# Between two loops: cross products moved ahead, a thought chain on column groups, skewed batches, a query norm kept for the exponentials

## The chip, the cores and the metric

One core of one Trainium2 chip runs the whole program. The metric is the device time of one execution in microseconds. The kernel before took 1849.01 us (median of three runs, 1848.05 to 1849.95).

## The reference, cut to what matters

Two layers work on x of 4 batches, 512 tokens and 256 features, each as x + g * attention(modulated norm of x) and then x + g * feed-forward(modulated norm of x). The change lies in the first feed-forward, in the norm after it, and in the second attention:

```python
# first feed-forward ("thought"), K_STEPS = 4
x_norm = layer_norm(x, in_gamma, in_beta)
thought = x_norm[:, -1, :] @ agg_w + agg_b            # last token of each batch
for _ in range(K_STEPS):
    t = layer_norm(thought, pn_gamma, pn_beta)
    t = gelu(t @ d1_w + d1_b)                         # 256 -> 1024
    thought = thought + (t @ d2_w + d2_b)             # 1024 -> 256
broadcast = (thought @ bc_w + bc_b)[:, None, :]
gate = sigmoid(x @ gate_w + gate_b)
return layer_norm(x + gate * broadcast, out_gamma, out_beta)
...
# second attention, 16 heads of 128: norm over all 2048 features, before the split in heads
q = _rmsnorm(x @ wq.T + bq, gq); k = _rmsnorm(x @ wk.T + bk, gk); v = x @ wv.T + bv
scores = einsum(q and its channel rolls, k shifted by 16 sequence shifts) * scale
attn = softmax(scores mixed by w_mix); out = attn @ shifted v; return out @ wo.T + bo
```

## The kernel before, in words

The program is a row of blocks. In a block, several phases (functions) give each engine its instructions in order; engines wait for each other by semaphores. A block ends when all engines are done and each phase has given its semaphores back, with a barrier of all engines for each phase that has some.

Tokens lie in 16 tiles of 128 (`x`, `acc`: 128 partitions, 16 tiles, 256 features; four tiles to a batch, T = 4). For matmuls the normalised, modulated features lie transposed in `hTf` (two feature tiles, KT = 2, of 128 x 2048 tokens) and as a rounded high part and the rest, `hTh` and `hTl`. A product in this precision is three passes (`three_pass`, L102 to L104), so six matmuls for two feature tiles. Plain fp32 matmuls appear as two instructions each.

Between the loop of the first attention (`decay_attention`) and that of the second (`shifted_attention`) four blocks stand:

1. `statistics`, `scaled_residual`, `normalise`, `to_features`: scale and add the first attention's output, norm, transpose (L363), modulate (L377, L391), split (L395, L387, L405). PE has only the transposes.
2. `load_query_key_weights`, `thought`: two loads of 2 MB (L1108) and the chain on 4 rows. Per step: norm on VectorE with the power on GpSimd (L942 to L950, L987, L989), transposes, 256 to 1024 (L910: the 4 rows are the stationary operand, four calls of 512 columns), bias and Gelu in two halves (L969, L997), eight tiny transposes (L917), 1024 to 256 (L921: eight calls of 256 columns), add (L975). PE fills in two gate products a step, ScalarE their Sigmoid (L1002).
3. `gram`, `statistics`, `add_ffn0`, `normalise`, `to_features`, `gram_end`: gate times broadcast plus h (L1032), transposes to tokens (L1067), statistics, scales on GpSimd (L1093 to L1099), normalise (L1080), gain and residual sum (L1046, L1049), the next norm, features. Beside it PE makes the cross products W^T W of query and key weights (L1129, 64 calls), which `query_key_norms` needs: the sum of squares of a projected token is h^T (W^T W) h + 2 b^T W h + b^T b.
4. `query_key_norms`, `first_loads1`: 16 items (query/key, batch, feature tile): product with the cross products, times h (L1260), split (L1272 on ScalarE, L1287 on GpSimd), totals over partitions with a ones matrix (L1206), own token picked (L1249), power (L1282), spread over partitions and copied for both query and key (L1217, L1276).

Then the loop of 16 heads and 4 batches, 64 units of about 10.7 us. For a unit PE computes scores (L1440), the output projection of the unit before, the query and key projections of the next, transposes of the probabilities (L1461), the values' projection (L1428) and the weighted sum (L1479). VectorE subtracts and masks with a running minimum (L1649), adds the outputs (L1616), multiplies query and key outputs with the inverse norms (L1596, L1606) and copies half of the transposed probabilities (L1667). ScalarE makes the exponentials (L1549).

The lines around the query output and the exponential:

```python
dve.scalar_tensor_tensor(qT[:], ps[:, bpq, :], bqk[:, 0:1], rbq[:, b * S:(b + 1) * S], ALU.add,
                         ALU.mult).then_inc(s_q, 1)
...
reach(act, s_max, 4 * u + t + 1)
act.activation(pr[:, t, :], Sm[:, t, :], ACT.Exp, bias=nmx[:, t:t + 1], scale=-1.0,
               accum_out=den[:, b % 2, t:t + 1]).then_inc(s_exp, 1)
```

## Time and profile before

| | us |
|---|---|
| median of three runs | 1849.01 |
| the profiled execution | 1848.17 |
| its span, first to last instruction | 1846.2 |
| PE, DVE, ACT, POOL busy | 1684.9, 1122.9, 731.7, 748.4 |

PE is the matmul engine (PEld its weight loads), DVE is VectorE, ACT ScalarE, POOL GpSimd, SP the engine that issues the loads. The span leaves out what lies before the first and behind the last instruction. In the table by stretches each row gives the stretch in us from the span's start, its length, each engine's busy time with its number of instructions, the granted clock of PE as a share of 2.4 GHz, the share of the DMA engines and GB/s. A row of the timeline gives start, length, engine, line, operation, what it writes and reads with shapes, how many instructions are merged, and in brackets the idle time before it and what ended that.

### The profile page before, as it was taken

The numbers are of one execution on the slowest core, as the hardware profiler recorded it, in microseconds if no ns is written. First come the engines' busy times: TensorE is split into PE (matmuls) and PEld (weight loads), VectorE is DVE, ScalarE is ACT, GpSimd is POOL, SyncE is SP. The second block draws the span as 40 slices with busy tenths as digits, with TensorE's granted clock in tenths as the row PEclk, the third lists the DMA queues.
The fourth block names the chain that finished last, engine by engine and source line by source line (L and its number), as shares of the span: only waits on it lengthen the run. The fifth ranks groups of instructions, "written<-read, shape, count | busy, mean of one in ns | idle before, by whom it ended". The sixth has DMA issues, their size and how long they took to land. (4 is left out here: it accounts for less than half of the span.)

```text
span 1846.2 us, 38370 instructions
## 1 busy us (share of the span) xinstructions
PE 1684.9 (91%) x13116; PEld 1450.3 (79%) x13116; DVE 1122.9 (61%) x2852; ACT 731.7 (40%) x1622; POOL 748.4 (41%) x690
## 2 busy tenths in 40 slices
PE   4899999999999999657878999999999999996597
PEld 1699999999999999523657888888888888885486
DVE  5466565656555665653754666666666666667676
ACT  3333334433333334233413443444344444443464
POOL 2355555555555555520762222222222222224455
PEclk8799999999999999869988999999999999998699
DMA  6000000000000000020001111111211111110001
GB/s 216 17 20 19 19 19 19 19 19 19 31 22 19 19 21 3 1 92 1 1 20 26 45 49 41 41 41 47 53 41 41 47 42 41 41 36 12 1 13 35
DMA packets 41830, 60.22 MB, mean 33 GB/s; under 512 B 6024, under 2 KB 32428, under 8 KB 41520
## 3 DMA queue, kind: packets, MB, share of 16 engines
q1 hardware_dynamic: 41776, 59.54, 11.4%
q8 instruction: 29, 0.48, 0.1%
q14 instruction: 25, 0.20, 0.0%
...
## 5 line engine op out<-in xcount | busy, mean ns | idle before, releaser
L1699 POOL TENSOR_TENSOR c_v<-c_v_raw,c_wv_and_bv 128x512 f32<-128x512 f32 x64 | 81.1, 1267 | 498.1 <-ACT c_v_raw L1532 498.1
L1639 DVE TENSOR_TENSOR c_attnT_lo<-c_ps,c_attnT_hi 128x512 fp32r<-128x512 f32 x64 | 44.3, 692 | 200.9 <-ACT c_attnT_hi L1565 200.9
L102 PE MATMUL a_ps<-a_w_hi,hTh 128*128 128x256 f32 x512 | 151.5, 296 | 8.2 <-POOL a_w_lo L725 8.2
L1549 ACT ACTIVATE c_probs<-c_masked_scores,c_minus_max 128x256 f32<-128x256 f32 x256 | 127.2, 498 | 59.8 <-DVE c_minus_max L1649 59.8
L104 PE MATMUL a_ps<-a_w_hi,hTl 128*128 128x256 f32 x512 | 144.9, 283 | 0.0
L103 PE MATMUL a_ps<-a_w_lo,hTh 128*128 128x256 f32 x512 | 144.7, 283 | 0.0
L650 DVE TENSOR_TENSOR a_k<-a_ps,a_sig_kv 128x512 f32<-128x512 f32 x64 | 44.3, 692 | 154.2 <-ACT a_sig_kv L604 154.2
L604 ACT ACTIVATE a_sig_kv<-a_ps 128x512 f32<-128x512 f32 x128 | 76.7, 599 | 136.9 <-PE a_ps L104 136.9
L1428 PE MATMUL c_ps<-c_wv_and_bv,hTf 128*128 128x128 f32 x1024 | 126.6, 277 | 0.0
L1440 PE MATMUL c_ps<-c_kT_wrapped,c_qT 128*64 128x256 f32 x1024 | 124.6, 385 | 1.4 <-DVE c_kT_wrapped L1606 1.4
L1428 PEld LDWEIGHTS c_ps<-c_wv_and_bv,hTf 128*128 128x128 f32 x1024 | 121.1, 194 | 0.0
L742 POOL TENSOR_TENSOR a_y_lo<-hTf,a_y_hi 128x512 fp32r<-128x512 f32 x64 | 83.2, 1300 | 90.4 <-ACT a_y_hi L634 90.4
L1616 DVE SCALAR_TENSOR_TENSOR acc<-c_ps,c_row_sum_recip,acc 128x256 f32<-128x256 f32 x256 | 112.0, 479 | 12.1 <-issue 3.4
L753 POOL TENSOR_TENSOR a_qT_decayed<-hTf,a_decays 128x512 f32<-128x512 f32 x64 | 81.6, 1275 | 80.7 <-DVE hTf L658 80.7
L665 DVE TENSOR_TENSOR hTf<-a_ps,masks 128x512 f32<-128x512 f32 x128 | 82.4, 686 | 50.3 <-PE a_ps L529 50.3
L102 PEld LDWEIGHTS a_ps<-a_w_hi,hTh 128*128 128x128 f32 x512 | 97.4, 190 | 16.6 <-POOL a_w_lo L725 9.0
L748 POOL TENSOR_TENSOR a_k_decayed<-a_k,a_decays 128x512 f32<-128x512 f32 x64 | 66.6, 1041 | 91.2 <-DVE a_k L650 82.0
L1560 ACT COPY c_probsT<-c_ps 128x512 f32<-128x512 f32 x64 | 37.5, 586 | 161.2 <-PE c_ps L1461 161.1
L102 PE MATMUL c_ps<-hTh,c_w_hi 128*128 128x512 f32 x256 | 101.2, 395 | 0.0
L103 PE MATMUL a_ps<-hTl,a_w_hi 128*128 128x512 f32 x256 | 101.1, 395 | 0.0
L102 PE MATMUL a_ps<-hTh,a_w_hi 128*128 128x512 f32 x256 | 101.1, 395 | 0.0
L103 PE MATMUL c_ps<-hTl,c_w_hi 128*128 128x512 f32 x256 | 100.9, 394 | 0.0
...
## 6 DMA issues: line engine op xcount, KB each, us to landing
...
wqk_and_biases<-in_wqk SPq DMA_DIRECT2D x2, 2056.0 KB, 10.0
...
```

What stands on the lines that cost most here:

```text
L102: pe.matmul(out, lh, rh, start=start, stop=False)
L103: pe.matmul(out, lh, rl, start=False, stop=False)
L104: return pe.matmul(out, ll, rh, start=False, stop=stop)
L604: act.activation(skv[:, 2 * i:2 * i + 2, :].rearrange("p t n -> p (t n)"), ps[:, bkv + i, :], ACT.Sigmoid).then_inc(s_sigkv, 1)
L665: ins = dve.tensor_tensor(s[:].rearrange("p (c i) -> p c i", c=T), ps[:, bsc + i, :].rearrange("p (c i) -> p c i", c=T), bcast(mk[:, i * P ...
L742: pool.tensor_tensor(yl[:], y, yh[:].bitcast(F32), ALU.subtract).then_inc(s_yl, 1)
L753: pool.tensor_tensor(qs[:, b % 2, :].rearrange("p (c i) -> p c i", c=T), q.rearrange("p (c i) -> p c i", c=T), bcast(dec[:, 0:P], 1, T), A ...
L1428: mm = pe.matmul(ps[:, bpv, t * P:(t + 1) * P], hTf[:, kt, c], wvb[:, kt * P:(kt + 1) * P], start=kt == 0, stop=kt == KT - 1)
L1440: mm = pe.matmul(score_tile(t)[r:r + HALF], qT[:, n:n + HALF], kx[:, n:n + KEYS], start=True, stop=True)
L1549: act.activation(pr[:, t, :], Sm[:, t, :], ACT.Exp, bias=nmx[:, t:t + 1], scale=-1.0, accum_out=den[:, b % 2, t:t + 1]).then_inc(s_exp, 1)
L1616: ins = dve.scalar_tensor_tensor(d, ps[:, bo + t // 2, (t % 2) * D:(t % 2 + 1) * D], rd[:, b % 2, t:t + 1], d, ALU.mult, ALU.add)
L1699: pool.tensor_tensor(v[:, b % 2], v0[:], bcast(wvb[:, D:D + P], 1, T), ALU.add).then_inc(s_v, 1)
```

## The change

Blocks 1 to 4 become two. The first does the residual block and beside it everything that needs only weights: both loads, the cross products (in `beside_transposes`: product 0 ahead of the first batch's transposes, 1 ahead of the second's, 2 and 3 behind the last) with their copies, the split of the gate weights. The second, `middle`, holds the thought chain and all that followed it.

In the chain, 1024 columns are computed as four groups of 256, each into its own 32 partitions of one PSUM bank, so Gelu is one pass on 128 x 256 and two transposes of 128 x 128 follow; the 1024 to 256 product is four groups of partial sums, copied and added by a matmul with a selector (`CS`), which accumulates in PSUM with the row and its bias. Bias rows enter through matmuls with the identity. One gate product goes into a step.

Behind the chain each engine's list is written out by batch, on a skew: while batch b is multiplied with the cross products, b+1 is modulated and b+2 or b+3 normalised. Times-h products of all four (query/key, feature tile) pairs of a batch go to `z`; the totals use ones of 32 columns into four groups of partitions, without a split; only the key's inverse norm is spread. The query's inverse norm stays as a column per token (`rrms`) and is applied as the `scale` of the exponential; its bias is the minimum times the same column, two small products a unit on VectorE. The query output is only bias plus projection.

The tiles of the first loads of the second attention lie in the chain's former weights, and those six loads go out once the last row is copied (`s_bcr`).

The diff, cut to its core (moved code that stays the same and the lists of semaphores are left out):

```diff
+CS = CE + B * P
+CW = CS + B
...
+            if beside_transposes:
+                beside_transposes(pe, b)
...
-            if gram_part and b == 0:
-                for part in (6, 7):
-                    gram_part(pe, part)
+        if beside_transposes:
+            beside_transposes(pe, B)
...
+    def products(pe, n):
+
+        j, m = n // KT, n % KT
+        pe.wait_ge(g["s_wqk"][j], 16)
+        for h in range(H1):
+            mm = pe.matmul(ps[:, n, 0:D + 1], wn[:, j, h, m * P:(m + 1) * P], wn[:, j, h, :],
+                           start=h == 0, stop=h == H1 - 1)
+        mm.then_inc(s_G, 1)
+
+    def beside_transposes(pe, b):
+        for n in ((0,), (1,), (), (), (2, 3))[b]:
+            products(pe, n)
...
+    def finish_scalar(act):
+        act.wait_ge(g["s_ffn0"], 16 * g["ffn0_dmas"])
+        act.copy(gwh[:], w["gate_w"][:]).then_inc(s_gwh, 1)
+        for n in range(4):
+            act.wait_ge(s_G, n + 1)
+            act.copy(gr["hi"][:, n // KT, n % KT, :], ps[:, n, 0:D]).then_inc(s_hi, 1)
+            act.mul(gr["c2"][:, n // KT, n % KT:n % KT + 1], ps[:, n, D:D + 1], 2.0).then_inc(s_c2, 1)
...
+        sp.wait_ge(s_bcr, 1)
+        sp.dma_start(land[:, 0:3 * D], a["w1"][0]).then_inc(s_first, 16)
...
+            reach(pe, s_gelu, k)
+            for c, out in groups(bd1):
+                pe.matmul(out, cn[0:B, CI:CI + 32], w["d1_b"][:, c * D:(c + 1) * D], start=True, stop=False,
+                          skip_group_check=True)
+            gate(k + 2)
             transpose_rows(k + 2)
+            pe.wait_ge(s_nT, k + 2)
+            for kt in range(KT):
+                for c, out in groups(bd1):
+                    mm = pe.matmul(out, nT[:, kt, :], w["d1_w"][:, kt, c * D:(c + 1) * D], start=False,
+                                   stop=kt == KT - 1, skip_group_check=True)
+            mm.then_inc(s_d1, 1)
+            pe.wait_ge(s_rowb, k + 1)
+            pe.matmul(ps[0:B, brow, 0:D], cn[0:B, CI:CI + B], row, start=True, stop=False, skip_group_check=True)
+            pe.wait_ge(s_gelu, k + 1)
+            for c in range(KT):
+                mm = pe.transpose(ps[:, bt, c * P:(c + 1) * P], gl[:, c * P:(c + 1) * P], cn[:, CI:CI + P])
             mm.then_inc(s_tra, 1)
             pe.wait_ge(s_aT, k + 1)
+            for i in range(KT):
+                for c, out in groups(bd2):
+                    mm = pe.matmul(out, aT[:, i, 32 * c:32 * c + 32], w["d2_w"][:, KT * c + i, :], start=i == 0,
+                                   stop=i == KT - 1, skip_group_check=True)
+            mm.then_inc(s_part, 1)
+            pe.wait_ge(s_pc, k + 1)
+            pe.matmul(ps[0:B, brow, 0:D], cn[:, CS:CS + B], part, start=False, stop=True,
+                      skip_group_check=True).then_inc(s_row, 1)
...
+        def totals(b):
+            pe.wait_ge(s_z, 4 * (b + 1))
+            reach(pe, s_vr, b)
+            for m in range(KT):
+                for j in range(2):
+                    for half in range(2):
+                        c = 32 * (2 * j + half)
+                        mm = pe.matmul(ps[c:c + 32, bto, 0:D], cn[:, CO:CO + 32], z[:, KT * j + m, half * D:(half + 1) * D],
+                                       start=m == 0, stop=m == KT - 1, skip_group_check=True)
+            mm.then_inc(s_tot, 1)
...
+            pe.wait_ge(s_rr, b + 1)
+            reach(pe, s_rb, b)
+            for t in range(T):
+                mm = pe.matmul(ps[:, bsp, t * P:(t + 1) * P],
+                               rr[:, 1, b * T + t:b * T + t + 1].broadcast_to([P, P]), cn[:, CI:CI + P],
+                               start=True, stop=True)
+            mm.then_inc(s_sp, 1)
...
+        gate(6)
+        to_tokens(0)
+        gate(7)
+        pe.matmul(ps[:, bsp, 0:2], cn[:, CO:CO + P], bs[:], start=True, stop=True).then_inc(s_bb, 1)
+        to_tokens(1)
+        to_tokens(2)
+        to_features(0)
+        to_tokens(3)
+        to_features(1)
+        products(0, 0, 1, 2, 3)
+        to_features(2)
+        products(1, 0)
+        totals(0)
+        products(1, 1)
+        transpose_totals(0)
+        products(1, 2, 3)
+        products(2, 0)
+        totals(1)
+        to_features(3)
+        products(2, 1, 2, 3)
+        transpose_totals(1)
+        products(3, 0)
+        totals(2)
+        products(3, 1, 2, 3)
+        spread(0)
+        transpose_totals(2)
+        totals(3)
+        spread(1)
+        transpose_totals(3)
+        spread(2)
+        spread(3)
...
+        def norm(n, gamma, beta, source):
+            reach(dve, s_rowT if n == 1 else s_row, 1 if n == 1 else n - 1)
+            dve.bn_stats(st4[:], source).then_inc(s_st4, 1)
+            dve.wait_ge(s_st4, n)
+            dve.bn_aggr(mv4[:], st4[:]).then_inc(s_mv4, 1)
+            dve.wait_ge(s_mv4, n)
+            dve.tensor_scalar(ve4[:], mv4[:, 1:2], FFN0_EPS, None, ALU.add).then_inc(s_ve4, 1)
+            dve.scalar_tensor_tensor(cen, source, mv4[:, 0:1], r[:, gamma, :], ALU.subtract, ALU.mult).then_inc(s_cen, 1)
+            if n > 1:
+                dve.tensor_tensor(row, source, r[:, 5, :], ALU.add).then_inc(s_rowb, 1)
+            dve.wait_ge(s_rs4, n)
+            dve.scalar_tensor_tensor(nrm, cen, rs4[:], r[:, beta, :], ALU.mult, ALU.add).then_inc(s_nrm, 1)
...
+        def times_h(b, *which):
+            reach(dve, s_tot, b)
+            for i in which:
+                j, m = i // KT, i % KT
+                dve.wait_ge(s_y, 4 * b + i + 1)
+                dve.scalar_tensor_tensor(z[:, i, :], ps[:, bz + m, :], c2[:, j, m:m + 1], hTf[:, m, cols(b)],
+                                         ALU.add, ALU.mult).then_inc(s_z, 1)
+
+        def mean_squares(b):
+            dve.wait_ge(s_tott, b + 1)
+            sums = ps[:, bto, D:2 * D].rearrange("p (q j h r) -> p j h q r", q=2, j=2, h=2)
+            for j in range(2):
+                ins = dve.tensor_scalar(vr[:, j, tiles(b)].rearrange("p (h q) -> p h q", q=2), sums[:, j, :, :, 0],
+                                        bb[:, j:j + 1], (D1 if j == 0 else 1.0) / F1, ALU.add, ALU.mult)
+            ins.then_inc(s_vr, 1)
...
+            dve.tensor_copy(part, ps[:, bd2, 0:D]).then_inc(s_pc, 1)
...
+        gain(0)
+        statistics1(1)
+        add(0)
+        gain(1)
+        statistics1(2)
+        add(1)
+        modulate(0)
+        gain(2)
+        statistics1(3)
+        add(2)
+        modulate(1)
+        times_h(0, 0, 1)
+        gain(3)
+        times_h(0, 2)
+        add(3)
+        times_h(0, 3)
+        modulate(2)
+        times_h(1, 0, 1)
+        dve.wait_ge(s_bbd, 1)
+        mean_squares(0)
+        times_h(1, 2, 3)
+        times_h(2, 0)
+        modulate(3)
+        times_h(2, 1)
+        low(3)
+        times_h(2, 2, 3)
+        mean_squares(1)
+        times_h(3, 0, 1, 2, 3)
+        mean_squares(2)
+        mean_squares(3)
...
+        for k in range(K_STEPS):
+            act.wait_ge(s_d1, k + 1)
+            act.activation(gl, ps[:, bd1, 0:D], ACT.Gelu).then_inc(s_gelu, 1)
+            gate(k + 2)
+        gate(6)
+        gate(7)
...
+        normalise1(0)
+        normalise1(1)
+        normalise2(0)
+        modulate(0)
+        normalise1(2)
+        high(0)
+        normalise2(1)
+        modulate(1)
+        normalise1(3)
+        high(1)
+        normalise2(2)
+        modulate(2)
+        high(2)
+        copy_totals(0)
+        normalise2(3)
+        copy_totals(1)
+        modulate(3)
+        high(3)
+        copy_totals(2)
+        copy_spread(0)
+        copy_totals(3)
+        for b in range(1, B):
+            copy_spread(b)
...
+            if n > 1:
+                pool.wait_ge(s_nrm, n)
+                bias(n - 2)
...
+        scales1(0)
+        scales1(1)
+        scales2(0)
+        scales1(2)
+        scales2(1)
+        low(0)
+        scales1(3)
+        scales2(2)
+        low(1)
+        scales2(3)
+        low(2)
+        for b in range(B):
+            rrms(b)
...
-                reach(act, s_max, 4 * u + t + 1)
-                act.activation(pr[:, t, :], Sm[:, t, :], ACT.Exp, bias=nmx[:, t:t + 1], scale=-1.0,
+                if t % 2 == 0:
+                    reach(act, s_max, 2 * u + t // 2 + 1)
+                act.activation(pr[:, t, :], Sm[:, t, :], ACT.Exp, bias=nmq[:, t:t + 1], scale=rr[:, 2, b * T + t:b * T + t + 1],
                                accum_out=den[:, b % 2, t:t + 1]).then_inc(s_exp, 1)
...
-            dve.scalar_tensor_tensor(qT[:], ps[:, bpq, :], bqk[:, 0:1], rbq[:, b * S:(b + 1) * S], ALU.add,
-                                     ALU.mult).then_inc(s_q, 1)
+            dve.tensor_scalar(qT[:], ps[:, bpq, :], bqk[:, 0:1], None, ALU.add).then_inc(s_q, 1)
...
-                                         ALU.add, ALU.min, nmx[:, t:t + 1]).then_inc(s_max, 1)
+                                         ALU.add, ALU.min, nmx[:, t:t + 1]).then_inc(s_min, 1)
+                if t % 2:
+                    reach(dve, s_min, 4 * u + t + 1)
+                    dve.tensor_tensor(nmq[:, t - 1:t + 1], nmx[:, t - 1:t + 1], rr[:, 0, b * T + t - 1:b * T + t + 1],
+                                      ALU.mult).then_inc(s_max, 1)
...
+            run((load_query_key_weights,), (statistics, "n1_"), (scaled_residual,), (normalise, "n1_"), (prepare_middle,),
+                (to_features, "n1_", 4), (finish_prepare,))
...
+            run((middle,))
...
```

## Rows read from the trace of the kernel before

**Rows 1.** Table by stretches: four between the loops, and the second loop.
```profile
770.00:808.00 38.00, 7.58 (x32) 6.41 (x32) 27.66 (x61) 11.18 (x20) 21.13 (x23) 0.54 0.00 0
808.00:868.90 60.90, 50.51 (x202) 21.89 (x202) 20.12 (x52) 20.26 (x24) 3.98 (x10) 0.92 0.18 70
868.90:930.90 62.00, 41.46 (x193) 35.18 (x193) 44.21 (x94) 21.02 (x42) 40.57 (x40) 0.80 0.00 1
930.90:980.90 50.00, 43.45 (x194) 35.75 (x194) 20.34 (x85) 13.93 (x25) 26.17 (x19) 0.87 0.07 18
980.90:1688.00 707.10, 698.64 (x5204) 600.79 (x5204) 449.48 (x1602) 291.32 (x849) 175.20 (x177) 0.99 0.17 42
```
**Rows 2.** Timeline of one step of the thought chain, VectorE and PE.
```profile
842.84 0.17 DVE L952 COPY t_normedT<-t_ps 128x8 f32<-128x8 f32 x1 [0.38 <-PE t_ps L890]
852.77 0.41 DVE L975 TENSOR_TENSOR t_row<-t_row,t_ps 4x256 f32<-4x256 f32 x1 [3.71 <-PE t_ps L921]
854.84 0.47 DVE L950 SCALAR_TENSOR_TENSOR t_normed<-t_centred,t_rstd,w_rows 4x256 f32<-4x256 f32 x1 [0.46 <-POOL t_rstd L989]
855.68 0.17 DVE L952 COPY t_normedT<-t_ps 128x8 f32<-128x8 f32 x1 [0.38 <-PE t_ps L890]
...
843.06 3.60 PE L910 MATMUL t_ps<-w_d_w,t_normedT 128*4 128x512 f32 x8 [0.26 <-DVE t_normedT L952]
849.12 3.62 PE L921 MATMUL t_ps<-w_d_w,t_geluT 128*4 128x256 f32 x16 [0.28 <-DVE t_geluT L972]
```
**Rows 3.** Timeline of the sums of squares, POOL: one pair of items.
```profile
948.65 2.55 POOL L1287 TENSOR_TENSOR g_z_lo<-g_z,g_z_hi 128x512 fp32r<-128x512 f32 x2 [1.17 <-ACT g_z_hi L1272]
```
**Rows 4.** Timeline of the third stretch, POOL and VectorE; last, a row of its groups.
```profile
883.33 1.11 POOL L1093 TENSOR_SCALAR f_var_eps<-f_meanvar 128x4 f32<-128x4 f32 x1 [1.32 <-DVE f_meanvar L1041]
886.88 0.24 POOL L1099 TENSOR_SCALAR f_minus_mean_rstd<-f_mean_rstd 128x4 f32<-128x4 f32 x1
...
881.40 1.42 DVE L1038 BATCH_NORM_STATS2 f_stats<-f_ps 128x6 f32<-128x256 f32 x4 [3.23 <-PE f_ps L1067]
883.16 1.19 DVE L1046 TENSOR_TENSOR acc<-acc,BR 128x1024 f32<-128x1024 f32 x1
...
L1080 ACT ACTIVATE acc<-f_ps,f_minus_mean_rstd,f_rstd 128x256 f32<-128x256 f32 x16 | 7.7, 564 | 32.2 <-POOL f_minus_mean_rstd L1099 32.2
```
**Rows 5.** Weight loads' landing, PE's clock behind a start, cross products, end of a block.
```profile
DMA to landing us min/median/max: 7.7/10.0/12.2
...
816.00:820.00 4.00, 3.74 (x11) 0.88 (x11) 1.64 (x4) 0.00 (x0) 0.00 (x0) 0.81 0.89 382
...
885.56 3.64 PE L1129 MATMUL k_ps<-wqk_and_biases 128*128 128x257 f32 x16
...
924.01 3.90 POOL L1145 TENSOR_TENSOR gram_lo<-k_gram,gram_hi 128x512 fp32r<-128x512 f32 x2
930.73 0.33 SPq L805 DMA_DIRECT2D w_landing<-in_w  x1
```
**Rows 6.** Timeline of the second loop: an exponential and PE, then the third unit.
```profile
1301.79 0.49 ACT L1549 ACTIVATE c_probs<-c_masked_scores,c_minus_max 128x256 f32<-128x256 f32 x1
1302.71 0.39 PE L102 MATMUL c_ps<-hTh,c_w_hi 128*128 128x512 f32 x1
1305.50 1.03 PE L1461 MATMUL c_ps<-const,c_probs 128*128 128x128 f32 x8
...
1329.65 0.68 DVE L1667 COPY c_probsT<-c_ps 128x512 f32<-128x512 f32 x1
1330.71 0.39 PE L1479 MATMUL c_ps<-c_probsT,c_v 128*128 128x128 f32 x2
```
**Rows 7.** Timeline of the second loop, PE: scores in two groups of 64 columns.
```profile
1310.04 1.95 PE L1440 MATMUL c_ps<-c_kT_wrapped,c_qT 128*64 128x256 f32 x16
```
**Rows 8.** Timeline of the sums of squares: the same operation beside a POOL subtraction and without.
```profile
956.63 0.75 DVE L1254 TENSOR_SCALAR g_mean_eps<-g_sums,g_bias_total 128x16 f32<-128x16 f32 x1
967.79 0.23 DVE L1254 TENSOR_SCALAR g_mean_eps<-g_sums,g_bias_total 128x16 f32<-128x16 f32 x1
```

617 lines of the change are left out of this document (264 added, 353 removed).

## The prediction

> **What bounds the kernel now.** Read first the table by stretches [rows 1]. The second attention's loop keeps PE (the matmul engine) busy for 698.6 of 707.1 us at a granted clock of 0.99, the 2.4 GHz level; only fewer matmuls could shorten it, and the change takes none out. The first loop isn't touched. The change works in the 210.9 us between the loops: PE is busy for 7.6 of 38.0, 50.5 of 60.9, 41.5 of 62.0 and 43.5 of 50.0 us there. These are chains, not a full engine.
>
> Next the order of time inside each stretch. In the thought chain one step runs from one copy of the transposed row to the next, 842.84 to 855.68, so 12.84 us, and PE's two groups of matmuls for four rows take 3.60 and 3.62 us of it [rows 2]. In the stretch of sums of squares, a pair of items costs the 2.55 us of two POOL (GpSimd) subtractions and the 1.17 us POOL waits for its input: 3.72 us, eight times [rows 3]. In the stretch of gated output and norms, POOL's four tiny instructions for one batch take from 883.33 to 887.12, 3.8 us [rows 4].
>
> **The change part by part.** The sum is made against the profiled execution, 1848.17 us (span 1846.2 and 2.0 around it); the median of the shown runs, 1849.01, is 0.8 above it.
>
> *Residual stretch (was 38.0 us from 770.07).* The two loads of the q/k weights now go out at its start. They landed 7.7 and 12.2 us after their issue [rows 5], so PE starts the 128 cross-product matmuls at 777.8, after an idle spell, and so at the slow clock: at the next such start the clock was still 0.81 on average in 816 to 820, some 5.5 us after PE's first work [rows 5]. 16 matmuls in 3.64 us with a tail of 0.2 are 0.216 us each at full clock. First product: 13 at 0.43 and 19 at 0.216, 777.8 to 787.4. Then by PE's new order: transposes 1.0, second product 6.9, transposes 1.0 and 1.0, a short wait for features of batch 1, transposes 1.0 (798.9, as before), the last two products 13.8: 812.7. Two ScalarE copies and a subtraction follow, 1.25 us. The phase end costs 2.8 to 3.0 us where five phases give their semaphores back, as at 927.91 to 930.73 [rows 5], and this stretch now has five. End 816.9, so 46.9 us: +8.9. Bounds +7 to +13, the upper with POOL's and VectorE's (DVE's) copies in each other's way. The splits of the gate weights, the copies and the low part of the cross products lie beside PE's products.
>
> *Thought chain (was 60.0 us to the finished broadcast).* A step now: four column groups of 32 columns over two feature tiles. If four groups stream together, 16 instructions take four times 0.213 (a single stream of 256 columns: 3.62 over 16, less its tail [rows 2]) plus a tail: 1.1 us, instead of 3.6, for each of the two groups of matmuls. Then Gelu, straight on 128x256 of PSUM, 0.6 (a pass of that size takes 0.564 [rows 4]); two transposes and a copy 0.6; the copy of the partial sums 0.45 (0.41 for the same length [rows 2]); the matmul that adds them 0.6; sum to normed row: was 853.18 to 855.31, 2.1, now 2.25 (epsilon comes to DVE from POOL, and the biased row is computed ahead of the last operation); transposes and copy 0.55 as now. 1.1+0.6+0.6+1.1+0.45+0.6+2.25+0.55 = 7.25. ScalarE's changes between Gelu and Sigmoid stay under the rest of the step, and one gate product instead of two (1.4 us: two such products take from 1302.71 to 1305.50 [rows 6]) stays under the norm. Before the steps: first row, norm, two gates, one projection, second norm: 7.6 instead of 9.2. Three whole steps, a last one without norm, 4.45, and 2.45 for the broadcast: 7.6 + 21.8 + 4.45 + 2.45 = 36.3: -23.7. That four groups run together no row shows. Two do: 16 score instructions of 256 columns in 1.95 us [rows 7], where one stream takes 3.62 [rows 2]. Bounds for each of the eight groups of matmuls: 1.05 (four together) to 3.6 (none). I take four, since the two-group row shows the full doubling.
> The Trainium skill, "TensorE: Matmul & The Clock Gate", section "Measured speedup vs the span model", gives 3.07 for four tiles rather than 4. By it each of the eight would be 0.25 longer and the sum 2 us higher; no row here has four.
>
> *Gated output, norms, features, sums of squares (was 112.8 us from 868.05 to the loop's start at 980.9).* Each batch runs on a skew. I lay out the queues of DVE, POOL, ScalarE and PE in the new order, with 1.42 and 0.38 for a batch's statistics, 1.19 and 1.23 for gain and residual sum, 1.93 for a batch's normalisation, 0.75 for a product with h, 1.4 for a gate or q/k product, and POOL's scales at 3.8 beside DVE's sums, 2.6 else [rows 4, 6]. From the finished broadcast (0): gated batches to 1.4 and 2.8; transposes (PE cold again) to 3.0; statistics to 4.8; scales 7.5; normalised 9.5; gain 10.7. The next batches' gains end at 19.5, 28.3 and 39.2: a period of about 9, made of statistics, sum, scales and normalisation in a ring. Residual sums end at 15.5, 24.3, 33.1, 42.9. Products for batch 0 start at 32.3 (its cold clock costs 2 us), batch 2's at 49, batch 3's at 57, and end at 64; last multiplication 64.7, totals, their copy and transposition 67.3, the mean 67.7, POOL's power 1.6, spread and copy 1.6: 71. DVE is busy for about 47 of it. End of phase 1.2 as now. 72.2 instead of 112.8: -40.6. What goes: the eight rounds of 3.72 (totals now take no split), half of the spreads, two phase ends, and the four batches' products standing behind the last normalisation. What is late next: the ring of 9 us. Bounds 62 (POOL at 2.0 throughout) to 90 (rival C). The six first loads of the second attention move before the broadcast's end and stay covered by this stretch.
>
> *Second loop.* The query's output drops one operand: 0.75, now 0.70 to 0.80. DVE gets two dependent products of two elements each per unit, 0.21 each with their wait: +0.45 per unit in DVE's queue, 64 units; behind them wait the last masks, the sums, both projections' outputs and the probability copy. The first exponential waits for the second mask as well, 0.55 later. Cover: exponentials feed transposes that PE starts 3.2 us after the second one's end (1302.28 against 1305.50) [rows 6]. The copy of the probabilities ends at 1330.33 in the third unit of a head, where PE wants it at 1330.71; in the other units I read 1.1 us of room. So only 16 units pay, 0.1 to 0.15 each: +2, bounds 0 to +10.
> Contention: a DVE operation on 128x16 took 0.75 at 956.63 under a POOL subtraction, 0.23 at 967.79 without one [rows 8]; it ran until POOL's instruction ended. In units one and four of a head POOL works beside the masks; I place one wait of 0.7 there, inside their 1.1.
> The Trainium skill, "SBUF — State Buffer", section "Who interferes with whom", says that a DVE instruction with two SBUF inputs is blocked for the whole of a GpSimd instruction that reads SBUF. The row agrees, and the rule speaks against the new products.
>
> Sum: +8.9 - 23.7 - 40.6 + 2 = -53.4; 1848.2 - 53.4 = 1794.8, as a median 1795.6: **1795.5 us**.
>
> **Rivals.** *B, the chain stays slow.* PE's share in a step falls to about two thirds; if the granted clock falls to its 1.2 GHz level, each step pays 0.85 twice, 0.6 for the smaller matmuls, and bias and gate products at 3.65 no longer fit under the norm, 1.4: 3.7 by 4 is +15, 1811. If four groups run as two pairs, +7, 1802; if one by one, +20, 1816. For: 0.54 granted in 770 to 808 with PE busy for a fifth. Against: 0.92 over the old chain, and 0.80 even where PE had a third idle [rows 1].
> *C, the skew is lost.* DVE and POOL shut each other out, or ScalarE's order holds a batch; the products stand behind the last batch. 46 us of the old stretch and then some 43 for products and totals: 90, +19, 1815. Against: PE has work of batch 0 at 32.
> *D, the loop pays.* Both small products meet POOL: 0.45 + 2 x 0.92 less 1.1 of room, in two units of four, at most 1.2 by 32, +38; half of it, 1815.
> *E, slower than before.* The same two products, in all units: with x us per unit the loop gets 16 (x + 3 (x - 1.1)) longer, the third unit having no room. It eats the gain of 55 from x = 1.69 on. At 2.3, the worst of D in every unit, +94: 1888. For: no such operation is in this loop. Against: 0.45 by dependent operations of that size, and POOL idle beside two of four units.
>
> **How the numbers follow.** Forecast 0.58 (its own range 1785 to 1805), B 0.19, C 0.13, D 0.07, E 0.03. Faster: all but E and a remnant, 0.96; within 0.2%, about what a measurement of this kernel can tell from no change, 0.01; slower 0.03. Range: 1785 to 1816, which takes in B's and C's full prices and leaves out D's top and E.
>
> **What would show it.** Residual stretch: 47 us, with the last cross product at 812.7. Chain: 7.3 us from row copy to row copy, two groups of 16 matmuls of about 1.0 us, clock near 1.0; a step of 8.1, 9.8 or 11 says B. After it: 71 us; gains 9 us apart; a first q/k product 32 us after the broadcast; if it comes after 40, C. Loop: 64 units still of 10.7 with DVE 0.45 more each; PE waits for the probability copy in the third unit only. The forecast is wrong if the loop grows by more than 10 us or the stretch between the loops stays above 175.

## The result, and the profile after

The changed kernel takes 1802.3 us (median of 4 runs, 1801.6 to 1802.8) where the kernel before takes 1848.6 in the same comparison (4 runs): ratio 0.9748, 95% interval 0.9731 to 0.9765. The forecast was 1795.5, its own range 1785 to 1805. The profiled execution took 1801.78 us, its span is 1800.0.

First the table by stretches, as [rows 1]; columns are start and end, length, busy time with count of PE, PEld, DVE, ACT and POOL, granted clock, DMA share, GB/s. The cuts: start of the residual block, start of the thought chain, the finished broadcast, the start of the second loop, its last unit.

```profile
0.00:771.86 771.86, 734.50 (x6656) 656.24 (x6656) 447.77 (x782) 298.32 (x536) 395.73 (x360) 0.97 0.09 30
771.86:817.69 45.83, 34.19 (x161) 29.27 (x161) 30.41 (x69) 13.38 (x29) 22.81 (x24) 0.89 0.24 93
817.69:855.62 37.93, 32.56 (x250) 15.92 (x251) 13.65 (x48) 15.93 (x18) 12.17 (x9) 0.96 0.03 7
855.62:931.96 76.34, 51.76 (x277) 39.55 (x275) 47.51 (x112) 27.90 (x50) 32.67 (x44) 0.77 0.03 9
931.96:1640.00 708.04, 699.24 (x5194) 600.94 (x5195) 479.87 (x1729) 315.69 (x848) 175.29 (x177) 0.99 0.16 42
1640.00:1800.00 160.00, 113.82 (x648) 97.97 (x647) 113.30 (x177) 76.28 (x128) 85.89 (x62) 0.87 0.04 14
```

The second column against the prediction:

| stretch | before | predicted | after | off by |
|---|---|---|---|---|
| start of the program to the residual block | 770.1 | 770.1 | 771.9 | +1.8 |
| residual block | 38.0 | 46.9 | 45.8 | -1.1 |
| thought chain to the broadcast | 60.0 | 36.3 | 37.9 | +1.6 |
| broadcast to the second loop | 112.8 | 72.2 | 76.3 | +4.1 |
| second loop and tail | 865.3 | 867.3 | 868.0 | +0.7 |

The gain came where it was expected; 7.1 us of it are missing, in pieces of 1 to 4. In the broadcast's stretch the clock's 0.77 stands out: PE is idle for 24.6 of 76.3 us, and much of its work runs at 1.2 GHz.

Now the thought chain of after (timeline; start, length, engine, line, operands; in brackets the idle time ahead and what ended it), the lines that answer to [rows 2].

```profile
819.59 0.63 PE L103 MATMUL t_ps<-hTh,gate_w_hi 128*128 128x512 f32 x1
820.02 0.63 PE L104 MATMUL t_ps<-hTl,gate_w_hi 128*128 128x512 f32 x1
...
819.69 0.47 DVE L1144 SCALAR_TENSOR_TENSOR acc<-acc,t_row_rstd,rows_then_first 4x256 f32<-4x256 f32 x1 [0.29 <-POOL t_row_rstd L1346]
823.05 0.28 PE L981 MATMUL t_ps<-const,acc 4*128 4x4 f32 x2
...
827.01 0.17 DVE L1146 COPY t_normedT<-t_ps 128x8 f32<-128x8 f32 x1 [0.41 <-PE t_ps L981]
827.23 1.07 PE L1010 MATMUL t_ps<-w_d_w,t_normedT 128*32 128x256 f32 x16 [0.26 <-DVE t_normedT L1146]
834.14 0.17 DVE L1146 COPY t_normedT<-t_ps 128x8 f32<-128x8 f32 x1 [0.44 <-PE t_ps L981]
```

A step is 834.14 - 827.01 = 7.13 (was 12.84), and a group of 16 matmuls takes 1.07 (was 3.60). At the start, the normed row is ready at 820.16 and is transposed only at 823.05: between them PE finishes the first of two gate products and does the second, seven of the twelve matmuls 0.43 apart, the 1.2 GHz level.

The stretch behind the broadcast, timeline, what answers to [rows 4, 8]:

```profile
865.97 1.23 DVE L1187 TENSOR_TENSOR acc<-acc,BR 128x1024 f32<-128x1024 f32 x1 [2.25 <-ACT acc L1287]
874.82 1.23 DVE L1187 TENSOR_TENSOR acc<-acc,BR 128x1024 f32<-128x1024 f32 x1 [1.96 <-ACT acc L1287]
...
893.49 3.00 POOL L1370 TENSOR_TENSOR hTl<-hTf,hTh 128x1024 fp32r<-128x1024 f32 x1 [0.89 <-ACT hTh L1304]
894.84 2.73 DVE L1193 TENSOR_TENSOR x<-x,acc 128x1024 f32<-128x1024 f32 x1
900.12 1.25 PE L1077 MATMUL t_ps<-w_d_w,const 128*32 128x256 f32 x16 [1.89 <-DVE w_d_w L1216]
```

Two gains stand 8.85 apart. The residual sum at 894.84 takes 2.73 instead of 1.19: it ends 1.08 after POOL's subtraction. Behind it on DVE stands the last product with h of batch 0, for which PE waits 1.89.

### The profile page after: what moved, and what is told of

Same layout as the page of the kernel before. It is cut to its first block and busy times, and to the rows that moved or that the text cites. A ratio compares the mean times of both kernels' runs of the same rounds, so it can differ in the third digit from the quotient of the medians.

```text
span 1800.0 us, 38358 instructions
## 1 busy us (share of the span) xinstructions
PE 1666.1 (93%) x13182; PEld 1439.9 (80%) x13182; DVE 1132.5 (63%) x2916; ACT 747.5 (42%) x1609; POOL 724.6 (40%) x675
## 5 line engine op out<-in xcount | busy, mean ns | idle before, releaser
L1660 ACT ACTIVATE c_probs<-c_masked_scores,c_minus_max_scaled,rrms 128x256 f32<-128x256 f32 x256 | 151.0, 591 | 102.3 <-DVE c_minus_max_scaled L1763 102.3
L105 PE MATMUL c_ps<-hTh,c_w_lo 128*128 128x512 f32 x256 | 101.1, 395 | 0.0
```

The lines of the kernel that those rows point to most:

```text
L105: return pe.matmul(out, ll, rh, start=False, stop=stop)
L1660: act.activation(pr[:, t, :], Sm[:, t, :], ACT.Exp, bias=nmq[:, t:t + 1], scale=rr[:, 2, b * T + t:b * T + t + 1], accum_out=den[:, b % 2, ...
```

## The experiments

Each ratio is to the kernel before on the same chip, whose median there was 1848.9 to 1850.6. The intervals of the ratios are about 0.0015 wide to each side, some 2.8 us, so smaller differences between two kernels are read in their stretches. A comparison of stretches is one of single profiled executions, and executions of one kernel differ by up to 3 us, in one case below by 5.

### The chain: what makes 16 matmuls short

**serial_groups.** All matmuls of one column group, then all of the next.

```diff
-            for kt in range(KT):
-                for c, out in groups(bd1):
+            for c, out in groups(bd1):
+                for kt in range(KT):
...
-            for i in range(KT):
-                for c, out in groups(bd2):
+            for c, out in groups(bd2):
+                for i in range(KT):
```

> The changed kernel, with the eight groups of matmuls of the thought chain in another order only: all matmuls of one column group, then all of the next, instead of one of each in turn. Same 16 instructions each, same sums, same instruction count. Theory A (the four column groups stream together because neighbouring matmuls go to different groups): each group of 16 goes from 1.07 us to 13 or 14 streams of 0.21, 2.9 us (the last matmul of a column group still overlaps the first of the next); eight of them cost +14 to +16 us, the step from row copy to row copy goes from 7.13 to 10.8, the median from 1802.3 to about 1817. Rival B (the gain came from the smaller number of instructions or from reading fewer weights, not from running together): the group stays at 1.1 us and the median at 1802.

Measured: 1802.15 us, ratio 0.9739 (0.9724 to 0.9754). A group of 16 takes 1.09, a step 7.24. My price for the order, +14, was wrong by all of it. The chain takes 39.8 for 37.9, but only 0.4 of that lies in the four steps; 1.5 lie ahead of them (10.8 for 9.3), where nothing was edited. There the granted clock differs in the chain's first 4 us, first after, then this run:

```profile
817.69:821.69 4.00, 4.00 (x12) 2.66 (x13) 1.98 (x7) 0.58 (x1) 0.57 (x1) 0.66 0.00 0
817.63:821.63 4.00, 4.00 (x10) 2.23 (x11) 1.98 (x7) 0.00 (x0) 0.57 (x1) 0.50 0.00 0
```

Left open was whether the column groups have any part in the short groups.

**one_column_group.** All four quarters into the same 32 columns.

```diff
         def groups(bank):
-            return [(c, ps[32 * c:32 * c + 32, bank, 0:D]) for c in range(4)]
+            other = {bd1: 3, bd2: 7}[bank]
+            return [(c, ps[0:32, (bank, other)[c // 2], c % 2 * D:c % 2 * D + D]) for c in range(4)]
```

> The changed kernel, with the eight groups of 16 matmuls of the thought chain all written to the first column group (partitions 0 to 31), each quarter at its own place in two banks, where the changed kernel writes the quarters to four column groups. Same instructions, same order, same operands. It leaves out where Gelu and the sum of the parts look for their input, so the thought rows are wrong. The serial order cost nothing (1.09 us against 1.07 for a group of 16, median 1802.2), so either the order doesn't matter to column groups or these matmuls are short for another reason. Theory A (four column groups stream at once in any order): in one column group the 16 matmuls take 3.6 us, as the old chain's did, the step grows by 5.0 from 7.13 to 12.2, the chain from 37.9 to 57.6 or 58, the time to about 1822. Rival B (a stationary side of 32 columns is itself fast, the groups have no part in it): still 1.1 us, 1802.

Measured: 1830.47 us (one run). PE's timeline of this kernel, then the same group of serial_groups:

```profile
829.88 3.64 PE L1011 MATMUL t_ps<-w_d_w,t_normedT 128*32 128x256 f32 x16 [0.26 <-DVE t_normedT L1147]
834.72 3.64 PE L1023 MATMUL t_ps<-d_w_then_rbk,t_geluT 128*32 128x256 f32 x16 [0.28 <-DVE t_geluT L1159]
839.40 2.14 PE L1004 MATMUL t_ps<-d_b_then_w,const 4*32 4x256 f32 x8
```
```profile
835.88 1.09 PE L1010 MATMUL t_ps<-w_d_w,t_normedT 128*32 128x256 f32 x16 [0.26 <-DVE t_normedT L1146]
```

Same instructions, same stationary side of 32 columns: 3.64 in one group, 1.07 in four. So the four groups stream together, in both orders tried. The chain takes 64.9 instead of 37.9: eight times 2.57 and, not in my expectation, four times 1.5 for the bias matmuls (2.14 for 0.63), together 26.6 of 27.0.

### The chain's start

**one_gate_ahead.**

```diff
         gate(0)
-        gate(1)
         transpose_rows(1)
...
-            gate(k + 2)
+            gate(k + 1)
...
+        gate(5)
         pe.wait_ge(s_bcr, 1)
```

> The changed kernel, with one gate product ahead of the first norm's transposes instead of two; each later gate product stands one place later, the sixth behind the last step. Theory A (my forecast for the start of the chain missed because PE was still at its slow clock and the two gate products, 12 matmuls of 0.43 us, held the transposes of a row that was ready at 820.16 until 823.05): one gate ends about 2.6 us earlier at 820.5, the transposes start at 820.5 instead of 823.05, the start of the chain takes 7.1 us instead of 9.5, and the later gates stay under norms; the chain goes from 37.9 to 35.5, the median from 1802.3 to about 1800. Rival B (the second norm and its own gate product behind it are the limit at the slow clock: the gate product that was taken away in front stands there now): the start loses under 1 us, and the sixth gate adds up to 1.4 us at the end of the chain: 1802 to 1803.

Measured: 1801.37 us, ratio 0.9738 (0.9724 to 0.9751). Timeline of the start, which begins at 818.58 here:

```profile
822.24 0.37 PE L981 MATMUL t_ps<-const,acc 4*128 4x4 f32 x2
826.30 0.17 DVE L1146 COPY t_normedT<-t_ps 128x8 f32<-128x8 f32 x1 [0.43 <-PE t_ps L981]
...
853.95 0.28 PE L1030 MATMUL t_ps<-const,acc 4*128 4x4 f32 x2
854.27 0.17 DVE L1163 COPY t_normedT<-t_ps 128x8 f32<-128x8 f32 x1 [1.39 <-PE t_ps L1030]
```

The start takes 826.30 - 818.58 = 7.72, where after has 9.32 (827.01 - 817.69): the second gate product ahead of the transposes costs 1.6. My 7.6 was forecast with two products in front. An estimate from the rows of after: twelve matmuls 0.23 apart, as they are later in the chain, from 818.52 on would let the transposes start at about 821.4, and the start would take about 7.65. By it the miss is the slow clock under these two products. The chain as a whole gives back only 0.6 (37.35 for 37.93), since the sixth gate product stands ahead of the last transposes and DVE waits for them 1.39 instead of 0.38: rival B's second half.

### The residual block and the cold ring

**cross_products_later.** Two of the four cross products go between the transposes behind the broadcast.

```diff
-        for n in ((0,), (1,), (), (), (2, 3))[b]:
+        for n in ((0,), (1,), (), (), ())[b]:
...
+        cross(2, range(0, 8))
         to_tokens(1)
+        cross(2, range(8, 16))
+        cross(3, range(0, 8))
         to_tokens(2)
         to_features(0)
+        cross(3, range(8, 16))
         to_tokens(3)
```

> The changed kernel, with the last two of the four cross products (16 matmuls of 257 columns each, 6.9 us each at the full clock) taken out of the residual block and put between the transposes of the ring behind the broadcast, in four portions of 3.5 us where PE stood idle for 5.1, 6.9 and 4.8 us. Their copies and low parts go beside. Theory A (the products are what made the residual block 7.8 us longer, and PE's slow clock, 1.2 GHz in 863 to 890, is what holds the ring's transposes): the residual block shrinks from 45.8 to 33 or 34, as the last transposes end at 800 and features and phase end take 6 more; in the ring the transposes of 8 matmuls take 0.9 instead of 1.9 us, its period falls from 8.85 to 8.0 and the first q/k product comes 30 us after the broadcast instead of 32.6; the stretch from the broadcast to the loop takes 72 to 74 instead of 76.3. Median 1786 to 1789. Rival B (the products in the ring hold the transposes, because they run at the slow clock and take 7 us a portion): ring period 10 or more, stretch 82, median 1795. Rival C (the residual block is bound by its norms and copies, not by PE): it stays at 42 or more, median 1799.

Measured: 1795.03 us, ratio 0.9703 (0.9688 to 0.9717): 7 us better than after. Table by stretches, gains and first q/k product of this kernel (broadcast done at 852.8):

```profile
853.00:885.00 32.00, 25.25 (x129) 20.98 (x128) 26.40 (x76) 14.65 (x30) 16.46 (x26) 0.95 0.06 17
...
862.30 1.22 DVE L1205 TENSOR_TENSOR acc<-acc,BR 128x1024 f32<-128x1024 f32 x1 [2.25 <-ACT acc L1313]
870.29 1.23 DVE L1205 TENSOR_TENSOR acc<-acc,BR 128x1024 f32<-128x1024 f32 x1 [1.96 <-ACT acc L1313]
883.12 0.78 PE L103 MATMUL t_ps<-hTh,gram_hi 128*128 128x512 f32 x1
```

and of after, from the broadcast to the first q/k product:

```profile
855.62:888.20 32.58, 14.51 (x61) 11.92 (x60) 23.47 (x66) 13.38 (x25) 14.21 (x22) 0.57 0.07 20
```

PE busy for 25.3 us instead of 14.5, the granted clock 0.95 instead of 0.57, a batch's eight transposes to tokens 1.1 instead of 1.9, the ring's period 7.99 instead of 8.85, the first product 30.3 after the broadcast instead of 32.6: more work on PE made the chain around it faster. The stretch behind the broadcast takes 73.8 for 76.3. The residual block, however, fell only to 40.5, not to 33: theory A and rival C share it. Of its growth of 7.8 us, 5.3 belong to the last two products; the rest was not theirs. So most of the 7 us is the shorter block, and 2.6 are the ring. The time I expected was 1786 to 1789. Rival B's 1795 is met by chance, as its slow ring didn't come.

And the thought chain rose by 1.3, to 39.2, all of it ahead of the steps. PE is idle from 801.4 to 813.56 in this kernel, in after only from 814.25 to 817.69, and the chain's first 4 us run wholly at 1.2 GHz:

```profile
813.56:817.56 4.00, 4.00 (x10) 2.23 (x11) 1.98 (x7) 0.00 (x0) 0.57 (x1) 0.50 0.00 0
```

**products_later_and_spread.** The second product in portions, splits ahead of the features, one gate product in front, DVE's order as below.

```diff
+        for n, heads in (((0, range(16)),), (), ((1, range(4)),), ((1, range(4, 8)),), ((1, range(8, 16)),))[b]:
+            products(pe, n, heads)
```

> The kernel with the cross products in the ring (1795.0), with four more edits: the second product of the residual block in portions of 4, 4 and 8 matmuls beside the transposes of batches 2, 3 and behind (it held the transposes of batches 1 and 2 for 7 us), the split of the gate weights and the bias squares ahead of the features, one gate product ahead of the first norm's transposes, and DVE's order as in product_with_h_first. Theory A (the residual block is bound by that product in front of the transposes and by DVE's and POOL's work behind the features): residual block 36 to 37.5 instead of 40.5, chain 37.0 to 37.8 instead of 39.2, the stretch behind 71 to 73 instead of 73.8, median 1787 to 1790. Rival B (the block is bound by its norms): 39 to 40.5, median 1791 to 1793. Rival C (what is taken from one stretch comes back in the next, as with the norm put back): 1794 or more.

Measured: 1794.82 us, ratio 0.9703 (0.969 to 0.9716), no gain: residual block 39.5, chain 39.4, stretch behind 72.2, but loop and tail 869.3. That is rival C, and for the block rival B. The chain shows what took the gain: with one gate product in front its start takes 10.8 (one_gate_ahead: 7.7), and its first 10 us run at a granted clock of 0.52:

```profile
811.68:821.68 10.00, 9.74 (x30) 4.64 (x30) 4.02 (x14) 1.97 (x2) 2.50 (x3) 0.52 0.00 0
```

### Behind the broadcast: DVE's order

**product_with_h_first.**

```diff
-        times_h(0, 2)
-        add(3)
-        times_h(0, 3)
-        modulate(2)
+        times_h(0, 2, 3)
+        modulate(2)
+        add(3)
```

> The changed kernel with one edit in DVE's order: the last product with h of batch 0 and the feature output of batch 2 ahead of the fourth residual sum, which took 2.73 us under a POOL subtraction and in front of which PE waited 1.89 us for that product and then ran three matmuls in four at its slow clock (two products took 2.7 us instead of 1.4 each). Theory A (this wait and the slow clock behind it are 3 of the 4.1 us by which I missed the stretch behind the broadcast): PE doesn't wait before the totals of batch 0, the fourth batch's products start 2 to 3.5 us earlier than 61.9 us after the broadcast, the stretch takes 73 to 74.5 instead of 76.3, the median 1799 to 1800. Rival B (the fourth batch comes later by what the others gain, and PE waits for its features instead): 76 to 77, 1802.

Measured: 1800.77 us, ratio 0.9736 (0.9721 to 0.9751).

```profile
896.82 1.21 DVE L1193 TENSOR_TENSOR x<-x,acc 128x1024 f32<-128x1024 f32 x1
...
897.42 1.07 PE L1077 MATMUL t_ps<-w_d_w,const 128*32 128x256 f32 x16
```

No wait before the totals, the sum is back at 1.21, the stretch takes 74.1 instead of 76.3: 2.2 of the 4.1 us that I missed there. PE's last product ends 64.1 after the broadcast instead of 66.3, so the gain lies ahead of that. The whole time gains about 1.5, as loop and tail take 869.0. In all four kernels with this product ahead of that sum the time from the loop's start to its first low part is 25.4 to 25.6, in after 24.7, at the same mean clock of 0.80; one kernel without it, one_column_group, has 25.4 too.

### The second loop

**query_norm_back.**

```diff
-            dve.tensor_scalar(qT[:], ps[:, bpq, :], bqk[:, 0:1], None, ALU.add).then_inc(s_q, 1)
+            dve.scalar_tensor_tensor(qT[:], ps[:, bpq, :], bqk[:, 0:1], g["sqacc"][:, b * S:(b + 1) * S],
+                                     ALU.add, ALU.mult).then_inc(s_q, 1)
...
-                act.activation(pr[:, t, :], Sm[:, t, :], ACT.Exp, bias=nmq[:, t:t + 1], scale=rr[:, 2, b * T + t:b * T + t + 1],
+                act.activation(pr[:, t, :], Sm[:, t, :], ACT.Exp, bias=nmx[:, t:t + 1], scale=-1.0,
```

> The changed kernel with one part undone, all else of the change kept: the query's norm is again spread over partitions (four more spreads and four copies by DVE between the loops, the last of each in the tail) and multiplied into the query's output; the exponentials read their scale as an immediate again and DVE has no small products. Theory A (the loop's +2.7 us belong to this part: +1.5 in the last unit, where longer exponentials stand in the chain, the rest in the early ones): loop and tail go from 868.0 back to 865.3; the stretch before it pays 0.3 to 1.0 for the last spread; the median comes to 1799.9 to 1800.8, so this part of the change cost 1.5 to 2.5 us. Theory B (the two additional spreads and copies cost as much as they save): loop 865.3, stretch before +2.5, median 1802. Rival C (the loop's extra time is not from this part): loop stays at 868.

Measured: 1801.66 us, ratio 0.974 (0.9727 to 0.9754). Loop and tail fall by 3.6 to 864.5, and the stretch in front grows by 3.6 to 80.0: theory B, with larger numbers on both sides. The loop's 63 intervals from one low part of the output to the next take 681.8 us before, 685.4 after, 682.9 here; the last of them 7.12, 8.58 and 7.12. So this part of the change cost loop and tail 2.5 to 3.6 us and saved 3.6 in front of them, where four spreads of both norms take PE 2.0 us each instead of 1.1, most of them in its tail.

**scale_immediate.**

```diff
-                act.activation(pr[:, t, :], Sm[:, t, :], ACT.Exp, bias=nmq[:, t:t + 1], scale=rr[:, 2, b * T + t:b * T + t + 1],
+                act.activation(pr[:, t, :], Sm[:, t, :], ACT.Exp, bias=nmx[:, t:t + 1], scale=-1.0,
```

> The changed kernel, with the exponentials' scale an immediate -1 and the bias the unscaled maximum; the small products on DVE stay, and the exponentials wait for them as before. It leaves out the query's norm in the exponent. It parts the two costs that the change put into the loop. Theory A (an exponential that reads its scale per partition takes 0.09 us longer: 584/588/605 against 492/495/512 ns for the same tile): its time goes back to 495 ns, ScalarE's busy time falls by 24 us, and the loop gives back what the exponentials cost, most of +1.5 in the last unit and 0.1 elsewhere; loop and tail 866.3. Rival B (DVE's additional 0.45 us per unit is what the loop pays for): exponentials 495 ns, loop and tail still 867.7 or more. Rival C (the exponentials are longer for another reason, such as DVE and POOL on the same memory): they stay at 588 ns.

Measured: 1800.77 us, ratio 0.9737 (0.9723 to 0.975). The exponentials' group on the page of after, of this kernel, and of the kernel before (count, busy us, mean ns, idle ahead):

```profile
L1660 ACT ACTIVATE c_probs<-c_masked_scores,c_minus_max_scaled,rrms 128x256 f32<-128x256 f32 x256 | 151.0, 591 | 102.3 <-DVE c_minus_max_scaled L1763 102.3
```
```profile
L1660 ACT ACTIVATE c_probs<-c_masked_scores,c_minus_max 128x256 f32<-128x256 f32 x256 | 128.2, 502 | 102.5 <-DVE c_minus_max_scaled L1763 102.2
```
```profile
L1549 ACT ACTIVATE c_probs<-c_masked_scores,c_minus_max 128x256 f32<-128x256 f32 x256 | 127.2, 498 | 59.8 <-DVE c_minus_max L1649 59.8
```

The scale per partition makes each exponential 0.09 us longer. But the loop's intervals stay (685.3, the last 8.22), and loop and tail take 867.6: ScalarE's 23 us are hidden but for 0.36 in the last unit. What is left of the cost is DVE's small products and the wait for two masks, rival B; this run doesn't part these two. My forecast had no price for the longer exponential. The Trainium skill, "ScalarE: Activation LUTs", section "What ACT_TABLE_LOAD costs", gives about 93 ns for each operand that is read per partition instead of an immediate. The rows agree: 591 against 502 ns, 89 more.

**norm_as_scale_alone.** The same edits the other way round, in the kernel before.

```diff
+                if t % 2:
+                    reach(dve, s_min, 4 * u + t + 1)
+                    dve.tensor_tensor(nmq[:, t - 1:t + 1], nmx[:, t - 1:t + 1], rr[:, 0, b * T + t - 1:b * T + t + 1],
+                                      ALU.mult).then_inc(s_max, 1)
```

> The kernel before, with only the loop's part of the change: no norm on the query's output, two small products a unit on DVE, the exponentials with a scale per partition that wait for two masks. The spreads of the query's norm are left in, so the stretch between the loops stays the same. Theory A (this part costs the loop what undoing it gave back): loop and tail go from 865.3 to 868 or 869, of it +1.5 in the last unit; the median rises by 2.5 to 3.5 to about 1852. Rival B (the small products only cost in the changed kernel, where POOL's and ScalarE's work falls otherwise): within 0.5 of 865.3. It also tells of the first 770 us, which no edit touches: if this run starts its residual block at 770.1 as the kernel before and not at 771.5 to 772.9 as the five changed ones, the 1.8 us belong to the changed program; if it starts at 771 to 773, they are from run to run.

Measured: 1849.86 us, ratio 1.0001 (0.9992 to 1.0011). The loop's intervals take 685.7, the last 8.58, so they pay +3.9 here too, and loop and tail 868.8, as theory A has it. The median doesn't show it, where I expected +2.5 to +3.5. In the profiled execution 0.9 and 1.1 are made up elsewhere, without an edit: the residual block starts at 769.2, and the stretch between the loops is shorter. Why the medians don't show the 1.4 that is left stays open.

**later_first_and_clear_last.** cross_products_later with product_with_h_first and

```diff
             if b == 3:
+                if last:
+                    pool.wait_ge(s_exp, 16 * N)
                 ternary_weights(h)
```

> The kernel with the cross products in the ring (cross_products_later, 1795.0), with DVE's order of product_with_h_first, and one new edit: in the last unit of the second loop POOL's four bf16 operations of 0.92 us wait for the last exponential. In the last unit, 1.46 us longer than before in the changed kernel (7.12 to 8.58), one small product took 0.71 us beside such an operation and 0.16 without one. Theory A (POOL's operation blocks the small product): that product takes 0.16 and the last interval falls by 0.5 to 0.6, from 8.59 to 8.0; the rest of the 1.46 are the second small product, the wait for two masks and exponentials of 588 instead of 495 ns. Rival B (the long product is no block but a record's length, or the exponentials alone carry it): 8.5 or 8.6. For the whole: DVE's order gives its 2.2 us again behind the broadcast, stretch 71.5 instead of 73.8, median 1792 to 1793; or, if its gain hung on the cold clock that this kernel no longer has there, 1795.

Measured: 1795.4 us, ratio 0.9709 (0.9696 to 0.9723). The last unit in the timeline of after, then of this kernel:

```profile
1634.72 0.92 POOL L1824 TENSOR_TENSOR c_t_magnitudes<-c_t_magnitudes,c_t_bf 128x384 bf16<-128x384 bf16 x1
1634.94 0.71 DVE L1763 TENSOR_TENSOR c_minus_max_scaled<-c_minus_max,rrms 128x2 f32<-128x2 f32 x1
```
```profile
1626.22 0.16 DVE L1795 TENSOR_TENSOR c_minus_max_scaled<-c_minus_max,rrms 128x2 f32<-128x2 f32 x1
1627.19 0.16 DVE L1795 TENSOR_TENSOR c_minus_max_scaled<-c_minus_max,rrms 128x2 f32<-128x2 f32 x1
```

The product of two elements per partition took 0.71 and ended with POOL's operation (1635.65 and 1635.64); with POOL held back it takes 0.16, and the last interval falls from 8.59 to 8.04, by the 0.55 of theory A. The stretch behind the broadcast is 71.1, also as expected (71.5). Yet the median is no better than cross_products_later's, where I expected 1792 to 1793. The profiled execution's span is 2.2 shorter, but 1.6 of that lie in the first 770 us, which no edit touches; 2.6 behind the broadcast and 0.6 in the loop's intervals are gained, and nearly as much is lost. Where it went, in the table by stretches, from the loop's start to its first low part and from the last one to the end, first cross_products_later, then this kernel:

```profile
926.53:951.01 24.48, 17.24 (x110) 14.81 (x112) 12.41 (x33) 7.79 (x19) 7.96 (x6) 0.81 0.12 33
1636.52:1794.07 157.55, 112.07 (x636) 96.61 (x636) 113.36 (x177) 75.71 (x127) 85.86 (x62) 0.87 0.04 14
```
```profile
922.29:947.89 25.60, 18.37 (x110) 15.85 (x112) 12.41 (x33) 7.78 (x19) 7.95 (x6) 0.80 0.12 32
1632.83:1791.84 159.01, 113.55 (x636) 97.70 (x636) 113.33 (x177) 75.67 (x127) 85.80 (x62) 0.83 0.04 14
```

Both stretches hold the same 110 and 636 matmuls, no edit touches them, and they are 1.1 and 1.5 longer with PE busy for as much longer; in the tail the granted clock is 0.83 instead of 0.87. So the same matmuls ran slower. What moved the slow clock onto them isn't shown; at the loop's start the other kernels with DVE's new order have the same 1 us, in the tail no other kernel has it. The shortest profiled execution, 1794.0, is this kernel's all the same.

### Everything together, and the first 770 us

**later_and_all_repairs.**

```diff
+            for j, bank in ((1, bsp if b % 2 == 0 else bf), (0, ba + b % 2)):
...
-        products(3, 1, 2, 3)
         spread(0)
+        products(3, 1, 2)
+        spread(1)
+        products(3, 3)
```

> The kernel with the cross products in the ring and three more edits: one gate product instead of two ahead of the first norm's transposes, the sixth behind the broadcast; the last product with h of batch 0 ahead of the fourth residual sum on DVE (it stood behind a sum of 2.73 us and made PE wait 1.89); the query's norm back in the query's output, its spreads and copies in two more PSUM banks and moved ahead, so that only the fourth batch's stand in the tail. Theory A (each miss of my sum has its own cause): -1.6 in the chain (start 7.7 instead of 9.3), -1 to -2 behind the first products, -3.6 in the loop and tail and +1.0 in the tail of the middle; against the kernel with the later cross products alone -5 to -6, median 1781 to 1784. Rival B (they overlap with what the warm clock gives already): -2 to -3, 1785.

Measured: 1798.7 us, ratio 0.972 (0.9707 to 0.9733), one of five executions at 1794.2, the others at 1797.8 to 1799.5: by the median 3.7 worse than cross_products_later, where I expected -5, and outside both of my theories. Chain and loop with tail gain 1.4 and 1.2, but the stretch behind the broadcast takes 79.9 for 73.8. The first q/k product comes at 32.5 instead of 30.3. From it to the end of the last PE works almost without a gap (34.3 of 36.0 us), so the two pairs of spreads that I had moved in between, 2 us each, are paid in full. And DVE's gain of the fourth batch met POOL:

```profile
886.82 2.41 POOL L1415 TENSOR_TENSOR hTl<-hTf,hTh 128x1024 fp32r<-128x1024 f32 x1 [0.90 <-ACT hTh L1341]
887.93 2.39 DVE L1208 TENSOR_TENSOR acc<-acc,BR 128x1024 f32<-128x1024 f32 x1
```

**before_wider_constants.**

```diff
-CW = CE + B * P
+CW = CE + B * P + B
```

> The kernel before with nothing changed but the width of the tile of constants, four columns (16 bytes per partition) more, as the changed kernel has; every tile behind it stands 16 bytes further. In the first attention's loop, which no edit touches, the 63 intervals from one value output to the next take 679.8 us in the kernel before, 678.4 with a small tile put in behind it, and 680.8 to 681.2 in all eight changed kernels. Theory A (where the tiles stand in the memory sets this): it takes 680.8 to 681.2 here too, and the residual block starts above 771. Theory B (the wider load of constants at the start only): the intervals stay at 679.8, the loop starts later. Rival C (something else of the program): 679.8 and 770.1 as before.

Measured: 1849.51 us (one run). The first loop's 63 intervals take 679.9, the residual block starts at 770.7: a shift of the tiles by 16 bytes is not it. In all ten variants of the changed kernel the intervals take 680.8 to 681.2 (681.1 in after) and the block starts at 771.5 to 773.2; in the three programs without the change 678.4 to 679.9 and 769.2 to 770.7. So 1.3 of my 1.8 us are 0.02 per unit in a loop that no edit touches; the other 0.5 lie ahead of that loop. As each program was profiled once, it is the agreement of the eleven programs with the change that ties the 0.02 to the program and not to the run. What in the program does it stays open.

## Why the prediction was right or wrong

**Residual stretch** (46.9, measured 45.8). The mechanism held, and the steps came within about a microsecond:

```profile
779.94 9.62 PE L848 MATMUL k_ps<-wqk_and_biases 128*128 128x257 f32 x32 [9.47 <-DMA wqk_and_biases<-in_wqk]
790.27 7.12 PE L848 MATMUL k_ps<-wqk_and_biases 128*128 128x257 f32 x32
800.16 14.09 PE L848 MATMUL k_ps<-wqk_and_biases 128*128 128x257 f32 x64
```

The load landed 8.1 after its issue (7.7 forecast), the first product started cold and took 9.6, the last ended at 814.25, and the phase end took 2.4 where I had 2.8 to 3.0.

**Thought chain** (36.3, measured 37.9). Right in the step (7.25, measured 7.13) and in the choice of four groups at once: a group takes 1.07, where two at once took 1.95 [rows 7] and one_column_group takes 3.64. The Trainium skill's 3.07 for four row tiles ("TensorE: Matmul & The Clock Gate", section "Measured speedup vs the span model") would have made each group 1.3; the trace has 1.07 against 3.64, a ratio of 3.4, and the measurement decides. Rival B fell: the clock stayed at 0.96. The step that failed is the term "before the steps: 7.6", measured 9.3: it fits the two gate products at the full clock (7.65 by the estimate under one_gate_ahead), but at 1.2 GHz they hold the first norm's transposes until 823.05, about 1.7 longer. I had used the slow clock for the cross products one stretch earlier and forgot it here, behind the next idle spell.

**Gated output to the loop** (72.2, measured 76.3). Right: the ring of 9 (8.85), first product at 32.3 (32.6), POOL's scales. Mis-sized: what comes behind the first product. Batch 3's first product starts at 59.3, not 57, its last ends at 66.3, not 64, the last copy ends at 74.6, not 71, and the phase end is 1.8, not 1.2; in the timeline of after:

```profile
914.95 0.47 PE L103 MATMUL t_ps<-hTh,gram_hi 128*128 128x512 f32 x1
...
929.61 0.59 ACT L1312 COPY d_w_then_rbk<-t_ps 128x512 f32<-128x512 f32 x1 [1.31 <-PE t_ps L1091]
```

So 2.3 were lost by the end of batch 3's products, 1.2 from there to the last copy, 0.6 in the phase end. I had laid out the queues but priced DVE's residual sum at 1.23 everywhere, although [rows 8] show what an operation beside a POOL subtraction pays; here it paid 1.5, and PE waited 1.89 and came back at 1.2 GHz. product_with_h_first gives 2.2 of the 4.1 back, the part before the products' end; the other 1.9, behind it, were not tested.

By the Trainium skill, "SBUF — State Buffer", section "Who interferes with whom", a DVE operation with two inputs in SBUF contends with a POOL instruction that reads SBUF, and the one issued first keeps the other out for its whole length. The traces agree in three places: 894.84, 887.93 in later_and_all_repairs and the last unit's 0.71. They don't bear it out for every POOL instruction: DVE's 0.23 at 967.79 [rows 8] fell inside the first of these two powers of the kernel before, 2.94 us long.

```profile
965.96 5.81 POOL L1282 TENSOR_TENSOR g_rrms<-g_mean_eps,mhalf 128x16 f32<-128x16 f32 x2
```

**Second loop** (+2, measured +2.7 with the tail). The sum is near, in part by luck: the loop's 63 intervals grew by 3.7, and 1.0 of it came back in its start and the tail, where nothing was edited. The place was wrong in part. The third unit's +0.1 to +0.15 came: with only this part changed (norm_as_scale_alone) its interval goes from 11.39 to 11.50, the others of most heads by 0.04 at most. But 1.46 us fell in the very last unit, which I never looked at: no projections stand beside it, so exponentials and small products lie bare there. Of the 1.46, 0.55 are POOL's block and 0.36 the longer exponentials, each by an experiment; what is left, 0.55, I put down to the second mask, for which the first exponential now waits; that wasn't tested by itself. The "0.70 to 0.80" of the query output is 0.73. Rivals D and E stay far off: the products met POOL in the first unit of a head (0.74 and 0.37 us instead of 0.16), inside the room that I had read, and in the fourth, where I had also placed a wait, only in the last head.

**First 770 us** (0, measured +1.8). Not in any of my terms. I took for granted that what isn't edited doesn't move.
